# A two-layer decoder on eight cores: new step order, an earlier weight load, a feature stage fed by products, and expert sums kept in the bank

**Profiler page.** The page is one execution under the profiler, slowest core; times in us unless marked ns, Lnnn a source line. Parts: engine busy times, 40 slices in busy tenths (PEclk is TensorE's granted clock), DMA queues, the critical chain, the costliest instruction groups (busy, mean ns, idle before and its releaser), DMA issues.

```text
span 249.9 us, 6074 instructions; the slowest of 8 cores (246.2 to 249.9 us)
## 1 busy us (share of the span) xinstructions
PE 227.0 (91%) x2291; PEld 179.9 (72%) x2291; DVE 171.6 (69%) x477; ACT 98.5 (39%) x228; POOL 71.3 (29%) x120
## 2 busy tenths in 40 slices
PE   6599998999977799999999989898979799999994
PEld 2486587899765577788796545677766399999993
DVE  2479593254779985246975877969746468998776
ACT  2425651421356877863222555543521032221220
POOL 2839969600164000020304333744310100000000
PEclk9869999999999999999999999999979999999999
DMA  7499920000000073000000026867860004960000
GB/s 164 132 295 263 328 83 0 3 1 3 0 0 3 2 278 130 5 3 0 3 1 0 0 90 229 258 197 267 272 218 3 0 0 124 295 217 0 1 4 21
DMA packets 6877, 24.31 MB, mean 97 GB/s; under 512 B 1344, under 2 KB 1600, under 8 KB 6336
## 3 DMA queue, kind: packets, MB, share of 16 engines
q1 hardware_dynamic: 6560, 22.43, 28.3%
q10 hardware_dynamic: 288, 1.49, 2.4%
HBM read 23.70 MB, written 0.13 MB: 95 GB/s over the span
## 4 chain that ended last, share of the span: by engine, by line
PE 71%; DVE 10%; DMA 5%; POOL 5%; ACT 4%; issue 4%; SPq 0%; POOLq 0%; ACTq 0%; DVEq 0%
PE psum L810 66%; DVE area L1587 4%; DMA w_w_in<-in_w_in_dram 4%; PE psum L963 2%; DMA area<-area 1%; ACT area L727 1%; DVE H L1879 1%; DVE area L1747 1%; PE psum L829 1%; ACT area L637 1%; POOL area L1964 1%; POOL area L1976 1%; POOL area L2010 1%; POOL area L2008 1%; POOL area L1981 1%
## 5 line engine op out<-in xcount | busy, mean ns | idle before, releaser
L810 PE MATMUL psum<-area 128*64 128x65 f32 (+7 forms) x1264 | 94.5, 263 | 3.3 <-ACT area L596 1.1
L810 PEld LDWEIGHTS psum<-area 128*64 128x64 f32 (+5 forms) x1264 | 79.3, 142 | 16.5 <-issue 4.9
L1916 POOL TENSOR_TENSOR small_work<-small_work,pw 128x1 f32<-128x1 f32 (+1 forms) x16 | 9.2, 577 | 86.7 <-DVE small_work L1365 82.5
L810 PE MATMUL psum<-identb 128*128 128x512 bf16 x69 | 20.5, 419 | 3.8 <-POOL identb L2139 2.0
L786 ACT ACTIVATE area<-psum 128x128 f32<-128x128 f32 x34 | 9.4, 277 | 33.4 <-PE psum L810 32.4
L1587 DVE TENSOR_REDUCE area<-psum 128x2 f32<-128x512 f32 x32 | 19.7, 677 | 1.5 <-PE psum L810 1.5
L637 ACT ACTIVATE area<-psum 128x512 f32<-128x512 f32 x32 | 17.6, 596 | 3.8 <-PE psum L810 3.7
L727 ACT ACTIVATE area<-psum 128x512 f32<-128x512 f32 x24 | 12.6, 598 | 11.3 <-PE psum L810 11.3
L1879 DVE SCALAR_TENSOR_TENSOR H<-psum,area,H 128x256 f32<-128x256 f32 x32 | 15.5, 484 | 1.3 <-DVE area L1873 0.2
L1747 DVE TENSOR_REDUCE area<-psum 128x2 f32<-128x512 f32 x24 | 15.0, 682 | 1.7 <-PE psum L810 1.7
L810 PE MATMUL psum<-AT,w_mamba 128*128 128x128 f32 x128 | 15.6, 278 | 0.3 <-ACT AT L496 0.3
(11 more groups left out here) (283 smaller groups left out, 368.0 us busy)
## 6 DMA issues: line engine op xcount, KB each, us to landing
area<-in_experts_dram SPq DMA_DIRECT2D x31, 384.0 KB, 4.6
w_mamba<-in_mamba_dram SPq DMA_DIRECT2D x1, 2816.0 KB, 14.9
w_mamba<-in_mom_dram SPq DMA_DIRECT2D x1, 2440.0 KB, 9.5
w_fexp<-in_fexp_dram SPq DMA_DIRECT2D x1, 2056.0 KB, 22.4
w_w_in<-in_w_in_dram ACTq DMA_DIRECT2D x1, 1288.0 KB, 9.1
w_w_in<-in_experts_dram SPq DMA_DIRECT2D x3, 384.0 KB, 5.4
w_ctx<-in_ctx_dram SPq DMA_DIRECT2D x1, 512.0 KB, 4.7
w_rot<-in_rot_dram SPq DMA_DIRECT2D x1, 512.0 KB, 16.9
```

Of the source, the lines that this page charges most:

```text
L810: return nc.tensor.matmul(out, lhsT, rhs, start=first, stop=last)
```

**Old kernel.**

| what | value |
|---|---|
| time, median of 3 | 252.06 us (250.54 to 255.9) |
| time of the profiled execution | 251.61 us |
| its span, slowest core (of 246.2 to 249.9) | 249.9 us |
| TensorE busy | 227.0 us, 91% |
| TensorE weight loads busy | 179.9 us, 72% |
| VectorE busy | 171.6 us, 69% |
| ScalarE busy | 98.5 us, 39% |
| GpSimd busy | 71.3 us, 29% |
| chain of waits: TensorE, VectorE, DMA, GpSimd | 71%, 10%, 5%, 5% |
| bank-to-memory reductions of 128x512, mean | 677 ns |
| dummy and other 128x512 products in bfloat16, mean | 419 ns |
| load of the mixture weights, 2440 KB, issue to landing | 9.5 us |

**Task.**

```python
x = x + _L0_attn_ref(_layernorm(x), ...)      # state-space mixer, then a gated MLP
x = x + _L0_xattn_ref(_layernorm(x), ctx, ...)  # 32 heads of 8, rotated by position
x = x + _L0_ffn_ref(_layernorm(x), ...)       # 8 low-rank experts
x = x + _L1_attn_ref(_layernorm(x), ...)      # mixture of 6 attentions, 8 heads
x = x + _L1_xattn_ref(_layernorm(x), ctx, ...)  # feature block
x = x + _L1_ffn_ref(_layernorm(x), ...)       # 32 routed experts and a shared one

# mixture block, its end
attn = softmax(einsum('rbqhd,rbkhd->rbhqk', qe, ke) / D ** 0.5)
o = einsum('rbhqk,rbkhd->rbqhd', attn, ve)    # r: 6 experts
o = einsum('rbthd,rbth->bthd', o, rw)         # sum over the experts
o = o * silu(hidden_states @ Wg)
return o.reshape(b, t, VAL_DIM) @ Wo

# feature block: the softmax depends on ctx alone
attention = softmax(energy, axis=-1)          # rows sum to 1
x_m = einsum('bln,bmn->blm', layernorm(x), attention)
```

**Change tried.** The load of the mixture weights is issued as soon as the MLP's last product is done, ahead of the first half's row maxima in SyncE's program. The sum over the six experts scales in place in the bank and reduces from it. The turned rows of the feature stage come as sums of products: `XO` times the identity plus `w_ao` times the turned mixture output, in a bank of their own; they are not centred, and the mean is subtracted after the product with the map. In the mixture heads the weighing of a head stands ahead of the masks of a later one. The dummies at `aoF` (4) and `tT` (4) go; six at the first group of turned queries and four at the fourth group of maxima come. The order strings of all four engines are new.

```diff
@@ -81,19 +81,19 @@
 
 
 WEAVE = dict(
-    tensor=("333312230103110110102222210011201211010000103032123100000000000031000000101001100001011101000000"
-            "0111001111100000110010100011001111011011111101111111101110100101010100011111111011000011111"),
-    vector=("332313333331010002112101111000021110000011002313100000000000000000010011111111111111111101000101"
-            "00010101101111110011"),
-    scalar=("330231333233103111022210110210110000321330000031011100000000001001000000100111111101111111011011"
-            "010010011111110001001111"),
-    pool=("2222103233332222111000010011001101"))
-
-WARM = dict(start=12, hT=0, dt=0, cb=0, fT=5, fr=3, aT=1, aq=2, aek=2, aem=1, aoF=4, tT=4,
+    tensor=("333032203311110111002222210101021211010000100332131200000000000300001101000000110001010011100011"
+            "0100100001011100010010010101011110111101101111111111011100110101010100011110111111000011111"),
+    vector=("213333333330010111021012101100201101000011003213100000000000000000010011111111111111101111000100"
+            "10010100111111110011"),
+    scalar=("333312033233013111022210112011001000331320000031101010000000001000100000001111110111111111001111"
+            "010001011101111000110111"),
+    pool=("3222223033312221211000010010011101"))
+
+WARM = dict(start=12, hT=0, dt=0, cb=0, fT=5, fr=3, aT=1, aq=2, aek=2, aem=1, aoF=0,
             tout=3, eT=9, gate_up=3)
-WARM_TURN = {}
+WARM_TURN = {(0, 0): 6}
 WARM_MAX = {}
-WARM_ROWS = {}
+WARM_ROWS = {(0, 3): 4}
 WARM_SHIFT, WARM_AM = 3, {1: 4, 7: 3}
 WARM_AEK = {4: 2, 6: 3}
 WARM_AT = {1: 2}
@@ -319,7 +319,6 @@
         b.ANT = [view(0, 11472 + 64 * k, [AR, P], BF16) for k in range(2)]
         b.AMX = view(0, 11728, [P, AR])
         b.CO = view(0, 11736, [P, AR])
-        b.TMP = view(0, 11744, [P, AR, AV])
         b.AQO = view(0, 12160, [P, KD, P])
         b.APT = [view(1, 16384 + 1536 * k, [P, RH, ARP, NT, P]) for k in range(2)]
         b.AG = view(1, 19456, [P, AH * AV])
@@ -450,10 +449,9 @@
             def load_expert(n):
                 sp.dma_start(slots[n % SLOTS], io["experts"][n]).then_inc(expert_loaded[n % SLOTS], 16)
 
-            maxima_rows(0)
-
             sp.wait_ge(*K.ready("tensor", ("down", NT - 1)))
             sp.dma_start(packs["mom"][:, 0:size_of["mom"]], io["mom"]).then_inc(loaded["mom"], 16)
+            maxima_rows(0)
             maxima_rows(1)
 
             sp.wait_ge(*K.ready("tensor", ("xout", NT - 1)))
@@ -775,7 +773,7 @@
                     *K.step("scalar", name, frees=name))
 
             def feature():
-                own_turned("tT")
+                own_turned("aoutT")
 
             def experts_run():
                 own_turned("eT")
@@ -1281,21 +1279,29 @@
                         mom_masks(3)
                     if n + 2 < AH:
                         mom_max(n + 2)
-                    if n >= 1 and n + 3 < AH:
-                        mom_masks(n + 3)
                     if n == 0:
                         mom_raw_keys(4, 2)
                         mom_queries(4, later)
+                    if n >= 1:
+                        mom_weigh(n - 1)
                     if n == 2:
                         mom_raw_keys(6, 2)
-                    if n >= 1:
-                        mom_weigh(n - 1)
+                    if n >= 1 and n + 3 < AH:
+                        mom_masks(n + 3)
                     if n + 2 < AH:
                         mom_turn_max(n + 2)
                 turn_rows("aoF_first", b.AO[:, 0:A_FIRST * P], K.ready("vector", "a_gated_first"))
+
+                turned = take("aoutT")
+                pe.wait_ge(*K.ready("pool", "own_rows"))
+                for c in range(KD):
+                    mm(turned[:, own_of(c)], b.XO[:, own_of(c)], ident[:, :], c == 0, False)
                 mom_weigh(AH - 1)
 
                 pe.wait_ge(*K.ready("scalar", "aoF_first"))
+                for k in range(A_FIRST):
+                    for c in range(KD):
+                        mm(turned[:, own_of(c)], w_ao[:, k, own_of(c)], b.AYT[:, k, :], False, False)
                 ps = take("aout", BANKS)
                 for k in range(A_FIRST):
                     mm(ps[:, 0:D], b.AYT[:, k, :], w_ao[:, k, :], k == 0, False)
@@ -1304,15 +1310,18 @@
                 turn_rows("aoF", b.AO[:, A_FIRST * P:], K.ready("vector", "a_gated"), BANKS)
                 yield
                 pe.wait_ge(*K.ready("scalar", "aoF"))
+                for c in range(KD):
+                    last = mm(K.bank("aoutT")[:, own_of(c)], w_ao[:, A_FIRST, own_of(c)], b.AYT[:, A_FIRST, :], False,
+                              c == KD - 1)
+                last.then_inc(*K.step("tensor", "aoutT"))
                 mm(K.bank("aout")[:, 0:D], b.AYT[:, A_FIRST, :], w_ao[:, A_FIRST, :], False, True).then_inc(
                     *K.step("tensor", "aout"))
 
             def feature():
-                turn_rows("tT", b.OWN, K.ready("vector", "centred"), BANKS)
                 yield
                 ps = take("tout", BANKS)
                 stay_warm(ps, "tout")
-                pe.wait_ge(*K.ready("scalar", "tT"))
+                pe.wait_ge(*K.ready("scalar", "aoutT"))
                 times_rows(ps[:, 0:D], b.EXT, b.TPT).then_inc(*K.step("tensor", "tout"))
 
             def gate_up(n):
@@ -1752,13 +1761,13 @@
             def mom_combine(h):
                 dve.wait_ge(*K.ready("tensor", ("weighed_a", h)))
                 ps = shaped(K.bank(("ao", h))[:, 0:AR * VW], (AR, VW))
-                chain(nc.vector.reciprocal(b.CO[:, :], ps[:, :, AV]))
-                chain(nc.vector.tensor_tensor(b.CO[:, :], b.CO[:, :], b.RWO[:, h, :], ALU.mult))
-                chain(nc.vector.tensor_tensor(b.TMP[:, :, :], ps[:, :, 0:AV],
-                                              b.CO[:, :].unsqueeze(2).broadcast_to([P, AR, AV]), ALU.mult),
-                      frees=("ao", h))
-                nc.vector.tensor_reduce(b.AO[:, h * AV:(h + 1) * AV], b.TMP[:, :, :].rearrange("p r c -> p c r"), AX.X,
-                                        ALU.add).then_inc(*K.step("vector"))
+                inverse = K.bank(("ao", h))[:, AR * VW:AR * (VW + 1)]
+                chain(nc.vector.reciprocal(inverse, ps[:, :, AV]))
+                chain(nc.vector.tensor_tensor(b.CO[:, :], inverse, b.RWO[:, h, :], ALU.mult))
+                chain(nc.vector.tensor_tensor(ps[:, :, 0:AV], ps[:, :, 0:AV],
+                                              b.CO[:, :].unsqueeze(2).broadcast_to([P, AR, AV]), ALU.mult))
+                nc.vector.tensor_reduce(b.AO[:, h * AV:(h + 1) * AV], ps[:, :, 0:AV].rearrange("p r c -> p c r"), AX.X,
+                                        ALU.add).then_inc(*K.step("vector", frees=("ao", h)))
 
             def mom_heads():
                 mom_keys(0)
@@ -1799,13 +1808,13 @@
             def feature():
 
                 statistics(5, b.XO, 0)
-                nc.vector.tensor_scalar(b.OWN, b.XO, b.mv[:, 0, 0:1], None, ALU.subtract).then_inc(
-                    *K.step("vector", "centred"))
-                yield
+                yield
+                dve.wait_ge(*K.ready("tensor", "tout"))
+                chain(nc.vector.tensor_scalar(b.OWN, K.bank("tout")[:, 0:D], b.mv[:, 0, 0:1], None, ALU.subtract),
+                      frees="tout")
                 dve.wait_ge(*K.ready("pool", ("rstd", 5, 0)))
-                dve.wait_ge(*K.ready("tensor", "tout"))
-                chain(nc.vector.scalar_tensor_tensor(out=b.XO, in0=K.bank("tout")[:, 0:D], scalar=b.rstd[:, 0:1],
-                                                     in1=b.XO, op0=ALU.mult, op1=ALU.add), frees="tout")
+                chain(nc.vector.scalar_tensor_tensor(out=b.XO, in0=b.OWN, scalar=b.rstd[:, 0:1], in1=b.XO,
+                                                     op0=ALU.mult, op1=ALU.add))
 
             def routing():
```

**After the run.** Change in run time: -1.4%.

The changed kernel takes 248.02 us (median of 4, 247.42 to 249.82), the kernel before 251.62 us in the same comparison (4 runs): a ratio of 0.9864, 95% interval 0.9815 to 0.9914. It is 1.4% faster, 3.4 us by the ratio.

What follows compares the result with a forecast made beforehand. The prediction took TensorE to bound the kernel, 91% of the span busy. It summed 252.06 - 0.5 (feature stage) - 0.5 (sums in the bank) - 1.5 (new order) = 249.5 us, range 246.0 to 253.5.

Steps and rivals of the forecast that it cites:

- Feature stage: Block sum to feature sum: chain 1.5 us shorter, ten new products leave 1.0 us on the path; net gain 0.5 us.
- Sums in the bank: Mixture heads: reducing from the bank saves about 0.25 us a head, two heads on the path; gain 0.5 us.
- Place of the mixture load: Load issued at 88.14 us, far ahead of use; earlier issue frees the queue for second-half row maxima, gives nothing by itself.
- New order: Between 66 and 85 us: the new order fills some of TensorE's 5.07 us open time; gain 1.5 us.
- The way to slower: First half's row maxima behind the mixture load: if the MLP ends late, part of the transfer lands ahead of the heads; about 257 us.

**Why the prediction was right, and where its steps missed.**

The forecast was 249.5 us, 2.56 less than 252.06, within 246.0 to 253.5 (its terms of 0.5, 0.5 and 1.5 us give 249.56); measured were 248.02, by the ratio 3.4 us less, of which 3.19 show in the medians of the stretches. **The main cause is the new order of steps with the earlier load: the three stretches ahead of the mixture heads are 1.68 us shorter, about half of the 3.19 (11.87, 37.49 and 59.21 us in place of 12.73, 37.66 and 59.86), and with the order strings, the new dummies and the place of the load put back together they took 12.73, 37.66 and 60.00 us again.** Of this 0.86 us is one wait of TensorE for VectorE ahead of the MLP (0.87 to 0.88 us on every core before, none now), 0.17 lie between there and the block with 32 heads, and 0.65 are the place of the mixture load. The largest single gain is in the mixture heads, where seven heads take 31.52 us in place of 33.62, 2.10 less, through the sums in the bank and the weighing ahead of the masks together: with the sums put back into memory the heads took 33.39 us, with the masks put back ahead of the weighing 32.80. But 1.17 us of it are lost right behind, where TensorE waits for the row maxima of the last head to come through the queue, and 0.93 arrive. The feature stage brings 0.58 us: its chain is 1.70 us shorter, and the way to the sum that ends the mixture 1.12 longer.

That 249.5 lies near 248.02 is in part luck. The heads gained four times the forecast 0.5 us, and a wait that the forecast didn't have took over half of that back.

- **Feature stage, forecast net 0.5 us: right.** The chain was to get 1.5 us shorter and the products to cost 1.0; with this stage alone put back the kernel showed 1.70 and 1.37, net 0.33. Both terms were a little low. (The four dummies that the forecast sets against the products are those ahead of the sum that ends the mixture; four more that go stood behind it.) The last head's shorter sums are hidden behind these products.
- **Sums in the bank, forecast 0.5 us, two of eight heads on the path: mis-sized.** The step that failed is that only two heads lie on the path. The stretch of the heads shrank by 1.87 us through the sums, given the new order. The reduction went from a mean of 0.82 to 0.56 us, as forecast, but the small multiplication of the coefficients went from a mean of 0.36 us (up to 0.62) to 0.16 as well, as it no longer has both operands in memory while GpSimd works there; the forecast didn't have that. Of the 1.87 us only 0.75 reach the sum that ends the mixture; the rest goes into the longer wait for the last rows. The Trainium skill, in "SBUF — State Buffer", section "SBUF: two separate sides", says that a VectorE instruction with two operands in that memory and a GpSimd instruction that reads it exclude each other for the whole instruction; the traces agree, with a multiplication of 0.56 us that ends within 0.02 us of GpSimd's cast, and 0.17 us where no GpSimd instruction ran beside it.
- **Not in the forecast at all: weighing ahead of the masks.** In the heads it alone is worth 0.23 us, and with the sums in the bank 1.28, since TensorE otherwise stands 0.45 us a head for a bank.
- **Not in the forecast either: the gain is partly given back.** The maxima rows pass through the queue in which the expert weights are loaded. With the three expert loads between the seventh and the eighth head's rows issued behind the eighth's, the wait went from 5.59 to 4.06 us and the whole to 245.5 to 246.6 us. The Trainium skill, in "DMA: Bandwidth & Descriptors", section "Queues, rings and completion order", says that the transfers one engine issues share its row of rings, whose entries each DMA engine takes up in order. Two runs agree: the one just named, and the one in which the mixture load was put back ahead of the second half's rows, with up to 1.65 us of idle TensorE.
- **Place of the mixture load, forecast "nothing by itself": wrong.** The forecast looked only at when the weights are used. The second half's rows were issued behind the 2.4 MB load and waited for it: with the load alone put back, the stretch took 60.00 us (59.21 to 60.64) in place of 59.21 on all cores, and on one core TensorE stood 1.65 us.
- **New order, forecast 1.5 us out of the 5.07 us in which TensorE was idle between 66 and 85 us: size near by chance, place wrong.** Order strings and dummies gave 1.03 us, of which 0.86 lie between 35 and 47 us, ahead of the MLP, and 0.17 from there to the rotated heads. The open time between 66 and 85 us did fall, to 2.29 us, but 2.48 of the 2.78 us filled are dummies.
- **The way to slower, the first half's row maxima held up by the mixture load (257 us): did not come.** The load is issued at 64.58 us, 14.8 us ahead of the first rows at 79.40.

**What to carry to other kernels.**

Measure a part between two events of the trace, on every core: most stretches agreed within 0.1 us where the whole time scattered by 1%. When two engines pace a loop in turn, relieving one brings little (0.23 or 0.82 us in the heads here) and relieving both brings 2.10, so parts must not be judged alone. Follow a gain to the next event behind it: of these 2.10 us, 0.93 got past the next wait. And after a loop has been sped up, look at the small transfers that it waits for: they stand in the queue behind whatever large load was issued before them, and moving three such loads was worth 1.5 us here.

**What the runs showed of the hardware.**

A sum over a strided axis of 384 float32 numbers a partition took 0.56 us from a bank and 0.80 to 0.87 us from memory; no run tells whether the place or the stride of 256 bytes makes that.

TensorE's granted clock in the first stage differs from core to core within one execution. The windows of 11 to 20 us on cores 0 and 6 of the kernel before:

```profile
11.00:20.00 9.00, 8.82 (x28) 7.53 (x29) 5.71 (x25) 3.97 (x11) 4.88 (x6) 0.58 0.96 256
...
11.00:20.00 9.00, 9.00 (x33) 7.23 (x33) 7.57 (x29) 4.55 (x10) 5.48 (x6) 0.81 1.02 274
```

(They give the length, the busy time of TensorE, its weight loads, VectorE, ScalarE and GpSimd with instructions, the granted clock, DMA share and GB/s.) A mean of 0.58 means the lower of the two levels, 1.2 GHz of 2.4, for most of that window; 0.81 doesn't. Core 0 turned the MLP's first rows at 48.49 us, core 6 at 45.90. Of these 2.59 us, 1.06 were there at TensorE's first turn already (9.62 and 8.56 us), so 1.53 came behind it; how much of that the clock makes was not tested. Such scatter lies ahead of any difference between the kernels, and is the reason why stretches are compared from an event behind it.
